# An exponential moved half a step forward, a cast moved to the next step, and the last 577 keys in two equal pieces

**Profiler page.** The page is one execution under the profiler, slowest core; times in us unless marked ns, Lnnn a source line. Parts: engine busy times, 40 slices in busy tenths (PEclk is TensorE's granted clock), DMA queues, the critical chain, the costliest instruction groups (busy, mean ns, idle before and its releaser), DMA issues.

```text
span 1689.0 us, 27596 instructions
## 1 busy us (share of the span) xinstructions
PE 1540.7 (91%) x6885; PEld 1068.5 (63%) x6886; DVE 1312.6 (78%) x2247; ACT 847.3 (50%) x1561; POOL 714.4 (42%) x930
## 2 busy tenths in 40 slices
PE   6799999999999999999999999995489999989997
PEld 4566666666666666666666666664267777756665
DVE  1999999899898988989889898894344444448787
ACT  3455555565565655656556556553145555532121
POOL 3324345445455454555545555543600000036775
PEclk9999999999999999999999999997789999999999
DMA  5001101012020120101201011020654444424444
GB/s 159 1 15 37 52 13 65 26 52 77 14 64 25 51 76 13 64 22 55 76 13 64 19 58 64 14 62 13 193 156 150 145 142 140 142 87 131 132 144 145
DMA packets 111551, 125.50 MB, mean 74 GB/s; under 512 B 10295, under 2 KB 103278, under 8 KB 111470
## 3 DMA queue, kind: packets, MB, share of 16 engines
q1 hardware_dynamic: 77230, 71.08, 13.9%
q0 software_dynamic: 12352, 33.59, 6.4%
q10 hardware_dynamic: 21888, 19.93, 3.4%
HBM read 78.42 MB, written 46.14 MB: 74 GB/s over the span
## 4 chain that ended last, share of the span: by engine, by line
issue 35%; PE 33%; DVE 15%; POOL 13%; ACT 2%; DMA 1%; DVEq 0%; POOLq 0%; SPq 0%; ACTq 0%
PE scoreP L1172 16%; POOL work L555 6%; POOL expert_in L546 4%; PE outP L1172 4%; DVE work L995 4%; PE pvP L1172 4%; DVE best L991 3%; DVE work L985 3%; DVE best L977 2%; PE pvP L1323 2%; PE turnP L1395 2%; PE turnP L1172 1%; PE scoreP L1408 1%; PE turnP L1424 1%; POOL res L515 1%
## 5 line engine op out<-in xcount | busy, mean ns | idle before, releaser
L1323 PE MATMUL pvP<-mem,probT 128*128 128x257 f32 (+1 forms) x1664 | 403.7, 383 | 0.0
L555 POOL TENSOR_TENSOR work<-work 128x1024 f32<-128x1024 f32 (+1 forms) x128 | 220.4, 1742 | 399.8 <-ACT work L716 399.8
L1172 PE MATMUL scoreP<-memT,qT 128*128 128x512 f32 (+1 forms) x1024 | 368.9, 513 | 2.9 <-ACT work L729 1.7
L991 DVE MAX8 best<-work 128x8 f32<-128x1601 f32 x192 | 349.8, 1822 | 9.5 <-DVE work L985 1.1
L995 DVE MATCH_REPLACE8 work<-best,work 128x1601 f32<-128x1601 f32 x192 | 347.6, 1810 | 1.9 <-issue 1.9
L1323 PEld LDWEIGHTS pvP<-mem,probT 128*128 128x128 f32 (+1 forms) x1664 | 304.4, 191 | 51.5 <-issue 12.8
L1172 PEld LDWEIGHTS scoreP<-memT,qT 128*128 128x128 f32 x1024 | 180.4, 190 | 189.8 <-issue 184.4
L765 ACT ACTIVATE probT<-turnP 128x512 f32<-128x512 f32 (+1 forms) x256 | 129.2, 516 | 281.0 <-PE turnP L1263 279.0
L635 POOL DMA_INDIRECT work<-expert_out,gidx x128 | 126.3, 987 | 329.6 <-issue 310.1
L1263 PE MATMUL turnP<-ident,work 128*128 128x128 f32 (+1 forms) x832 | 134.2, 282 | 63.1 <-POOL work L555 55.2
L977 DVE MAX8 best<-work 128x8 f32<-128x1601 f32 x64 | 116.5, 1821 | 85.7 <-ACT work L729 85.7
(11 more groups left out here) (172 smaller groups left out, 2277.3 us busy)
## 6 DMA issues: line engine op xcount, KB each, us to landing
mem<-in_ctx_dram SPq DMA_DIRECT2D x16, 1536.0 KB
mem<-expert_in SPq DMA_DIRECT2D x144, 128.0 KB, 2.0
expert_out<-work ACTq DMA_DIRECT2D x144, 128.0 KB, 1.7
res<-in_x_dram SPq DMA_DIRECT2D x16, 512.0 KB, 7.0
out_dram<-res SPq DMA_DIRECT2D x15, 512.0 KB, 3.3
expert_in<-xn,slot_i POOLq DMA_INDIRECT x128, 2.4
memT<-in_L_ffn_Wd_dram SPq DMA_DIRECT2D x2, 1024.0 KB, 7.8
work<-expert_out,gidx POOLq DMA_INDIRECT x128, 2.8
```

The costliest lines, as they stand in the source:

```text
L555: nc.gpsimd.tensor_tensor(prob[:, a:z], prob[:, a:z], rest[:, j % 2, a:z], ALU.subtract).then_inc(s_masked, 1)
L991: nc.vector.max(b8, rest[:, q, :]).then_inc(s_topk, 1)
L1172: mm = pe.matmul(to, lhsT, rhs, start=(n == 0), stop=(n == len(terms) - 1))
L1323: mm = pe.matmul(pvP[:, 0:D + 1], probT[0:rows(c), c, :], mem[0:rows(c), mq, c, :], start=(c == 0), stop=(c == SC - 1))
```

**Timings so far.**

| what | value |
|---|---|
| median of 3 runs | 1694.09 us |
| profiled execution, its own time | 1690.9 us |
| its span | 1689.0 us |
| busy from 100 to 1100 us: TensorE | 952.2 us |
| VectorE | 921.5 us |
| ScalarE | 583.6 us |
| GpSimd | 494.8 us |
| granted TensorE clock there | 1.00 of full speed |
| exponential of `rest` (L716), one | 1.62 us |
| four tiles, from one copy of scores at j = 3 to the next (713.14 to 783.91 us) | 70.77 us |

**Computes.**

```python
x = x + attention(layernorm(x), ctx)     # x (16, 512, 256), ctx (16, 1601, 256), f32
x = x + moe(layernorm(x))                # 16 experts, 2 for each row, and a shared expert

def attention(query, mem, top_k=32):
    q, k, v = query @ Wq.T + bq, mem @ Wk.T + bk, mem @ Wv.T + bv
    scores = einsum('btd,bsd->bts', q, k) / sqrt(256)
    # only the 32 largest scores of each row go into the softmax
    attn = softmax(where(is_in_top_32(scores), scores, -inf))
    return einsum('bts,bsd->btd', attn, v) @ Wo.T + bo
```

**Change tried.** ScalarE's exponential of `rest` for tile t-1 now stands in step t: beside the last pieces at j = 0, 1, 2, just ahead of the exponential of the scores; at j = 3 after the second piece of the preparation. It used to stand at the start of step t+1. GpSimd's cast of the slots to integers stands in the next batch's first step, behind the subtraction. The four key chunks have 512, 512, 289 and 289 columns in place of 512, 512, 512 and 65; the 1602nd column is zero, and is copied but not read afterwards.

```diff
-    CHUNKS = [(c, min(c + 512, S)) for c in range(0, S, 512)]
+    PART = (S - HALF + 1) // 2
+    SP = HALF + 2 * PART
+    CHUNKS = [(0, 512), (512, HALF), (HALF, HALF + PART), (HALF + PART, SP)]
...
+            def integers(b, q):
+                if since(b, 2):
+                    pool.wait_ge(s_scat[q], (b - q) * (TPB * 16) + 16)
+                pool.wait_ge(s_route, b * RK + RK)
+                pool.sem_inc(s_held["pool"], 1)
+                nc.gpsimd.tensor_copy(slot_i[:, q, :, :], slot[:, bass.ds(b * TPB, TPB), :]).then_inc(s_slot_i, 1)
...
+                if j == 0 and live(b, 3, B):
+                    integers(b - 3, (par + 1) % 2)
                 if j < 2 and live(b, 3, B):
                     pool.wait_ge(s_slot_i, b - 2)
                     scatter((par + 1) % 2, range(2 * j, 2 * j + 2))
...
-                if live(t, 2, NT):
-                    act.wait_ge(s_topk, t * TK - TK)
-                    nc.scalar.activation(rest[:, j % 2, :], rest[:, j % 2, :], ACT.Exp, bias=negmax[:, j % 2:j % 2 + 1]).then_inc(s_exp, 1)
...
-                    nc.scalar.activation(score[:, j % 2, HALF:S], scoreP[:, HALF:S], ACT.Identity,
+                    nc.scalar.activation(work[:, j % 2, HALF:SP].rearrange("p (c n) -> p c n", c=2),
+                                         scoreP[:, HALF:].rearrange("p (c n) -> p c n", c=2)[:, :, 0:PART], ACT.Identity,
                                          bias=rowc[:, par, j:j + 1]).then_inc(s_score, 1)
...
+                def exp_rest():
+                    if live(t, 1, NT):
+                        q = (j - 1) % 2
+                        act.wait_ge(s_topk, t * TK)
+                        nc.scalar.activation(rest[:, q, :], rest[:, q, :], ACT.Exp, bias=negmax[:, q:q + 1]).then_inc(s_exp, 1)
...
                     beside(i)
-                if j != 3 and live(t, 1, NT):
-                    act.wait_ge(s_neg, t)
-                    q = (j - 1) % 2
-                    nc.scalar.activation(prob, score[:, q, :], ACT.Exp, bias=negmax[:, q:q + 1]).then_inc(s_exp, 1)
+                    if j == 3 and i == 1:
+                        exp_rest()
+                if j != 3:
+                    exp_rest()
+                    exp_score()
```

More of the change, by code:

```diff
@@ L74, in xattn_moe_kernel @@
     NG = len(GROUPS)
-    CHUNKS = [(c, min(c + 512, S)) for c in range(0, S, 512)]
     HALF = 2 * 512
+    PART = (S - HALF + 1) // 2
+    SP = HALF + 2 * PART
+    assert HALF < S and PART <= 512 and SP - S in (0, 1)
+    CHUNKS = [(0, 512), (512, HALF), (HALF, HALF + PART), (HALF + PART, SP)]
     HALVINGS = D.bit_length() - 1
@@ L113, in xattn_moe_kernel @@
         mem = sb("mem", [P, 2, SC, D + 1])
-        memT = sb("memT", [P, 2, DC, S])
-        work = sb("work", [P, 5, S])
-        score, rest, prob = work[:, 0:2, :], work[:, 2:4, :], work[:, 4, :]
+        memT = sb("memT", [P, 2, DC, SP])
+        work = sb("work", [P, 5, SP])
+        score, rest, prob = work[:, 0:2, 0:S], work[:, 2:4, 0:S], work[:, 4, 0:S]
         probT = sb("probT", [P, SC, P])
@@ L260, in xattn_moe_kernel @@
         s_topk = sem("topk_step")
-        s_neg = sem("negmax_ready")
         s_exp = sem("exps_done")
@@ L486, in _ @@
             nc.gpsimd.memset(mem[:, :, :, D:D + 1], 1.0).then_inc(s_const, 1)
+            nc.gpsimd.memset(memT[:, :, :, S:SP], 0.0).then_inc(s_const, 1)
             nc.gpsimd.iota(iotaE[:], pattern=[[1, E]], base=0, channel_multiplier=0,
@@ L493, in _ @@
                 nc.gpsimd.dma_start(Wr_sb[:, c, :], Wr[c * P:(c + 1) * P, :]).then_inc(s_scat[c], 16)
-            pool.wait_ge(s_const, 8)
+            pool.wait_ge(s_const, 9)
             nc.gpsimd.affine_select(out=ident[:], in_=ident[:], compare_op=ALU.not_equal, fill=1.0, base=0,
@@ L610, in step @@
                     row_constants(b + 1, (par + 1) % 2)
[L611 to L621, removed]
+                if isinstance(b, int) and b == B + 1 and j == 3:
+                    integers(b - 2, par)
+                    pool.wait_ge(s_slot_i, B)
+                    scatter(par, range(TPB))
             walk(pool, step)
@@ L724, in step @@
                         act.wait_ge(s_topk, t * TK - 2 * TK + 2)
-                        act.wait_ge(s_exp, t * 2 - 3)
+                        act.wait_ge(s_exp, t * 2 - 2)
                     nc.scalar.activation(score[:, j % 2, 0:HALF], scoreP[:, 0:HALF], ACT.Identity,
@@ L767, in copy_probT, with exp_score @@
                                              ACT.Copy).then_inc(s_turnread, 1)
+                def exp_rest():
[3 more added lines that the diff above has]
+                        nc.scalar.activation(rest[:, q, :], rest[:, q, :], ACT.Exp, bias=negmax[:, q:q + 1]).then_inc(s_exp, 1)
+                def exp_score():
+                    if live(t, 1, NT):
+                        q = (j - 1) % 2
+                        nc.scalar.activation(prob, score[:, q, :], ACT.Exp, bias=negmax[:, q:q + 1]).then_inc(s_exp, 1)
                 for g in GROUPS[:2]:
@@ L798, in step @@
                         copy_memT((par + 1) % 2, m)
[L800 to L804, removed]
+                if j == 3:
+                    exp_score()
                 if j == 1 and live(b, -1, B):
@@ L889, in meanvar1 @@
                     nc.vector.bn_aggr(meanvar[:, n, :], stats[:, n, :]).then_inc(s_ln, 1)
-            dve.wait_ge(s_const, 10)
+            dve.wait_ge(s_const, 11)
             dve.wait_ge(s_bcol, 2)
@@ L983, in step @@
                     dve.wait_ge(s_topk, k0 + 1)
-                    nc.vector.tensor_scalar(negmax[:, q:q + 1], best[:, q, 0:1], -1.0, None, ALU.mult).then_inc(s_neg, 1)
+                    nc.vector.tensor_scalar(negmax[:, q:q + 1], best[:, q, 0:1], -1.0, None, ALU.mult)
                     nc.vector.match_replace(rest[:, q, :], best[:, q, 0:8], score[:, q, :], GONE).then_inc(s_topk, 1)
@@ L1160, in _ @@
         def _(pe):
-            pe.wait_ge(s_const, 10)
+            pe.wait_ge(s_const, 11)
             pe.wait_ge(s_small, 16 * 8)
@@ L1249, in step @@
                             pe.wait_ge(s_turnread, turn.now(DC * (NG - 1 - n)))
-                        mm = product(scoreP[:, a:z], [(qT[:, k, j * P:(j + 1) * P], memT[:, par, k, a:z]) for k in range(DC)])
-                        if z in (HALF, S):
+                        mm = product(scoreP[:, 512 * n:512 * n + z - a], [(qT[:, k, j * P:(j + 1) * P], memT[:, par, k, a:z]) for k in range(DC)])
+                        if z in (HALF, SP):
                             mm.then_inc(s_scored, 1)
```

**Forecast.** The prediction took TensorE to set the pace of the attention, with VectorE close behind. Its terms, 28 + 10 - 2 = 36 us gained, gave 1658 us, range 1642 to 1680.

**Outcome.** Run time went down by 1.8%.

The changed kernel takes 1664.01 us (median of 4 runs, 1660.77 to 1667.31) against 1693.76 us for the kernel before on the same chip: ratio 0.9824, 95% interval 0.9806 to 0.9841, so 30 us faster, 1.8%. The profiled execution took 1660.77 us, with a span of 1659.0 us (before: 1689.0).

A forecast was written before the change was run, and what follows sets the result against it.

The forecast's parts named there:

- The wait for the subtraction: Attention: TensorE's 29.4 us wait for GpSimd's subtraction goes nearly whole; 33 us over the whole attention, 28 counted.
- The cast: GpSimd at j = 0: the cast's new place frees GpSimd before the subtraction; no time given.
- The key chunks: TensorE's score matmuls: 5.38 us a tile, 0.16 less, 10 us over 64 tiles.
- The logits: At j = 0 their copy stands behind both exponentials, 1.62 us later, and VectorE waits for it; 2 us taken off.
- The way to the other side: Later logits and attention-result copies hold VectorE 1.6 us a batch, subtraction's wait only exchanged: 1705 us; slower 0.04.

**Why the prediction was right, and where it missed.**

The forecast was 1658 us (1642 to 1680), 36 us less; the measurement is 1664.01 us, 30 us less. The direction, the range and the engine that sets the pace were right. The sum was not right part by part: its largest term, 28 us for a wait that would go, brought about 13 us, and about 9 us came from a place to which it gave nothing. That the total came as near as it did is in part luck. The forecast gave 0.92 to "faster" and 0.04 to "the same"; if 2% is asked for (1660 us), the 1.8% measured is "the same", and 0.04 was too little for that, since the forecast's own range reached to 1680 us.

**The main cause of the gain.** In the kernel before, TensorE set the pace of the attention and waited for GpSimd's subtraction in three of four tiles, 27.5 us from 100 to 1060 us. ScalarE's exponential of `rest`, done half a step earlier, together with GpSimd's cast of the slots behind the subtraction, removes that wait from the stretch entirely. With those two parts and the old key chunks the kernel took 1670.83 us, 20 us less than the kernel before beside it: the 64 tiles took 1084.8 in place of 1098.2 us (13 us), and the drain, the work after the last tile's scores, 41.6 in place of 52.3 us (11 us), of which 2 us are lost outside the two (the profiled span fell by 22 us). The equal key chunks make the tiles another 9 us shorter, 1075.8 us. Neither moved instruction does it by itself: with the exponentials alone the kernel took 1684.56 us, with the cast alone 1685.67 us.

**The wait for the subtraction (28 us forecast).** That it would go was right. That its whole length would be gained was wrong: the term was mis-sized, and the tiles got 13 us shorter by it. Behind it stood another wait of the same TensorE instruction, for ScalarE's copy of the transposed attention result (`attT`), which the later end of the subtraction had hidden; it grew from 6.1 to 25.1 us in the same 960 us, so 19.0 of 27.5 us were handed on. Tile by tile, from TensorE's transposes of the attention result to the matmul that needs `attT`: the first tile of a batch of four went from 2.37 to 2.89 us to 1.76 us, the third from 1.77 to 1.76 us, and the fourth from 1.83 to 1.76 us, although TensorE had waited for the subtraction in all three. The proof that `attT` sets the 1.76 us is the changed kernel with that copy moved between the two copies of the scores: 1628.45 us, 32 us less again, while the same edit in the kernel before brought only 10 us.

**The cast (no time forecast).** It was said only that the new place frees GpSimd before the subtraction in the first tile of a batch. It was worth 6 us alone and 13 us on top of the moved exponentials. In the drain the cast had held the subtraction until VectorE's last routing reduction at 1157.6 us, though the exponentials were ready at 1151.1 us, and TensorE waited 13.4 us; with everything changed that wait is 3.5 us, and the drain is 9 us shorter. And with the exponentials moved, the cast would hold the subtraction in the first tile of every batch (its input ready at 657.9 us, started at 660.77 us). This is the term that was missing, and its drain part fills more than half of what the first term lost.

**The key chunks (10 us forecast).** The score matmuls of a tile went from 5.54 to 5.38 us, 0.16 us as worked out. With all else changed, the tiles were 9.0 us shorter with 512, 512, 289 and 289 columns than with 512, 512, 512 and 65, and the whole kernel 10 us by the ratios, 8 us by the profiled spans. That holds only because the wait had gone: with the chunks alone the kernel took 1702.14 us, 11 us more than before. The shorter matmuls then wait longer (38.1 us against 27.5), and in six batches, every second one of most of the run, TensorE's clock fell after a wait of 1.96 to 2.08 us, for 1.7 us of lost time each.

**The logits (2 us taken off).** VectorE's wait for them grew from 4.0 to 15.4 us in 960 us, 0.30 to 1.21 us in a batch. No cost of it shows: of TensorE's waits in those 960 us only 1.9 us are for VectorE, 3.5 us before. But no run moved the logits' copy alone, so that it costs nothing is argued and not shown.

**The way to the other side (1705 us).** A wait exchanged for another was the right fear, but the exchange was for two thirds of the wait and not for all of it.

**What to carry to other kernels.**

When one instruction, or two on the way to the same result, wait for several things, the list shows only the one that comes last; before a wait's length is booked as gain, look up when the others come, for the difference to the second is what can be won. Such changes don't add: the new key chunks brought 11 us more or 10 us less, and the attention result copied ahead 10 or 32 us less, depending on which wait stood in front, so try them together as well as one by one. An instruction that waits for a slow producer should stand behind those in its queue whose inputs are ready, above all where the pipeline runs empty.

**What the runs showed of the hardware.**

In the kernel with the new key chunks alone TensorE's clock fell after a wait of only 1.98 us in a stretch that was otherwise busy (granted clock 0.60 over the 4.1 us behind it), and did so in six of fourteen batches whose waits lay between 1.57 and 2.09 us, not always after the longest. GpSimd's two-piece subtraction took 3.16 us in some steps and 3.72 us in others with the same shapes; the cause wasn't tested. An f32 matmul of 289 columns follows its predecessor in 0.245 us, and the four of 65 columns in the last chunk cost about 0.095 us each (5.54 - 12 x 0.43, a quarter of it): 0.39 of the time for 0.22 of the columns.
